# Delta rounds: a new order of the matmuls ahead of the doubling levels, and the turned values scaled by ScalarE

**Profile.** How to read it: one execution, slowest core, us unless ns; L and a number is a source line. 1 busy time by engine, 2 the same in 40 slices (tenths; PEclk the granted TensorE clock), 3 DMA queues, 4 the chain that set the end, 5 groups by cost and what they waited for, 6 DMA issues and landing times. The chain is left out here.

```text
span 783.1 us, 16579 instructions; the slowest of 8 cores (766.7 to 783.1 us)
## 1 busy us (share of the span) xinstructions
PE 695.2 (89%) x6888; PEld 535.1 (68%) x6888; DVE 437.1 (56%) x889; ACT 323.5 (41%) x733; POOL 176.6 (23%) x163
## 2 busy tenths in 40 slices
PE   4978899888988898999987789999999998878998
PEld 3757787678777786788976445555556885645765
DVE  1896787688878698333542466666663224342111
ACT  3924643356315541222221466666663212452221
POOL 1040028000830056000150123333332000331211
PEclk9979999999999999665798899999999999889999
DMA  7430200202030304022004800000000592000700
GB/s 207 125 99 3 97 15 8 104 3 110 1 110 4 97 1 148 15 87 92 1 1 153 317 1 1 1 1 2 1 1 1 164 385 121 1 1 11 291 1 7
DMA packets 12617, 54.58 MB, mean 70 GB/s; under 512 B 2496, under 2 KB 6208, under 8 KB 8320
## 3 DMA queue, kind: packets, MB, share of 16 engines
q1 hardware_dynamic: 12112, 53.19, 19.9%
q10 hardware_dynamic: 432, 0.34, 0.2%
HBM read 53.35 MB, written 0.13 MB: 68 GB/s over the span
## 5 line engine op out<-in xcount | busy, mean ns | idle before, releaser
L1724 POOL TENSOR_SCALAR room<-room 128x1601 f32<-128x1601 f32 x32 | 51.3, 1602 | 127.4 <-DVE room L1713 127.4
L1178 POOL TENSOR_TENSOR dn_R<-dn_vp,dn_ks 128x512 f32<-128x512 f32 x8 | 10.0, 1269 | 253.6 <-DVE dn_ks L1336 253.6
L765 PE MATMUL bank<-xnT,pool 128*128 128x256 f32 x256 | 65.0, 410 | 1.8 <-DVE dn_AT L1253 1.8
L1692 DVE TENSOR_REDUCE room<-bank 128x1 f32<-128x800 f32 x64 | 60.6, 987 | 10.5 <-PE bank L1551 10.2
L1551 PE MATMUL bank<-room 64*128 64x400 f32 (+1 forms) x256 | 56.9, 551 | 3.9 <-ACT room L1645 2.8
L765 PEld LDWEIGHTS bank<-xnT,pool 128*128 128x128 f32 x256 | 50.8, 204 | 11.3 <-issue 3.1
L1645 ACT ACTIVATE room<-bank,room 128x800 f32<-128x800 f32 x32 | 29.8, 933 | 55.2 <-DVE room L1695 55.2
L1020 ACT ACTIVATE pool<-bank 128x512 f32<-128x512 f32 x32 | 18.6, 593 | 80.4 <-PE bank L765 62.8
L1566 PE MATMUL bank<-ident,room 128*128 128x128 f32 x384 | 48.7, 277 | 0.4 <-DVE pool L1703 0.4
L1579 PE MATMUL bank<-pool,room 128*64 128x256 f32 (+1 forms) x364 | 45.5, 386 | 2.4 <-ACT room L1660 2.4
L1566 PEld LDWEIGHTS bank<-ident,room 128*128 128x128 f32 x384 | 45.8, 148 | 0.7 <-DVE pool L1703 0.6
(11 more groups left out here) (304 smaller groups left out, 1470.7 us busy)
## 6 DMA issues: line engine op xcount, KB each, us to landing
pool<-in_m_w SPq DMA_DIRECT2D x12, 1152.0 KB, 8.9
pool<-in_dn_w SPq DMA_DIRECT2D x3, 2048.0 KB, 8.9
pool<-in_mla_tall SPq DMA_DIRECT2D x8, 704.0 KB, 5.1
room<-in_m_w SPq DMA_DIRECT2D x4, 1152.0 KB, 29.6
pool<-in_dn_wz SPq DMA_DIRECT2D x4, 1024.0 KB, 8.5
dn_wo<-in_dn_wo SPq DMA_DIRECT2D x4, 1024.0 KB, 5.5
pool<-in_dn_w SPq DMA_DIRECT2D x2, 1024.0 KB, 12.5
room<-in_mla_turned SPq DMA_DIRECT2D x1, 1602.0 KB, 8.8
```

Of the source, the lines that this page charges most:

```text
L765: last = nc.tensor.matmul(m.bank[:, bank, SEQ * a:SEQ * a + SEQ], w[:, k, 2 * hf + a, HW * ch:HW * ch + HW], m.xnT[:, k, :], start=(k == 0 ...
L1692: nc.vector.tensor_reduce(nh[:, u % 2, half:half + 1], m.bank[:, 2 * half:2 * half + 2, 0:width], mybir.AxisListType.XY, ALU.max, negate=T ...
L1724: nc.gpsimd.tensor_scalar(prob[:, u % 2, :], prob[:, u % 2, :], rec[:, u % 2:u % 2 + 1], 1.0, ALU.mult, ALU.mult).then_inc(s_pn, 1)
```

**Starting point.**

- time, median of 3 runs: 779.39 us
- the profiled execution: its time / span of its slowest core (7): 785.03 us / 783.1 us
- spans of the eight cores: 766.7 to 783.1 us
- mean granted TensorE clock, core 7 / core 2: 0.928 / 0.951
- busy on core 7: PE, DVE, ACT, POOL: 695.2, 437.1, 323.5, 176.6 us
- the front of round 2 on core 7, first kk product to first turn: 218.50 to 234.82 us
- the front of round 3 (the last), the same: 302.98 to 320.06 us

**Computes.**

```python
HK, HV, DK, DV, K_CONV, CHUNK = (16, 32, 128, 128, 4, 64)
...
M = jnp.where(strict, bc[..., :, None] * jnp.exp(diff) * jnp.einsum('nbhtd,nbhsd->nbhts', kc, kc), 0.0)
A = jnp.where(incl, scale * jnp.exp(diff) * jnp.einsum('nbhtd,nbhsd->nbhts', qc, kc), 0.0)
Tinv = jax.scipy.linalg.solve_triangular(I + M, jnp.broadcast_to(I, M.shape), lower=True)
u0 = jnp.einsum('nbhts,nbhsd->nbhtd', Tinv, bc[..., None] * vc)
w = jnp.einsum('nbhts,nbhsd->nbhtd', Tinv, (bc * jnp.exp(G))[..., None] * kc)
...
u = u0_ - jnp.einsum('bhcd,bhde->bhce', w_, S)
o = jnp.einsum('bhts,bhse->bhte', A_, u) + jnp.einsum('bhcd,bhde->bhce', qd_, S)
S = jnp.exp(gC_)[..., None, None] * S + jnp.einsum('bhcd,bhce->bhde', kd_, u)
```

**Modification.** In the front, the transposes of v come ahead of the transpose of k, and the two row swaps are no longer side by side: PJ 0 comes ahead of the first and PJ 1 ahead of the second, then PJ 2 and 3. In the last round `folded(0)` and `folded(1)` take the places of PJ 0 and PJ 1. The scaling of the four turned groups v moves from four VectorE operations (128x512) to sixteen ScalarE activations (128x128 each), ahead of ScalarE's copies of the projections. On VectorE the kd operations go between the two x0 subtractions. The level's fillers (`FILL`) stay as they are. In the last round the second fold's first step takes the bank place of PJ 1 instead of PJ 3.

```diff
@@ -431,13 +431,14 @@
     CH = range(2 + GR)
     NCH = len(CH)
 
-    FRONT = [("kk", c) for c in range(C)] + [("qk", c) for c in range(C)] + [("k",)]
+    FRONT = [("kk", c) for c in range(C)] + [("qk", c) for c in range(C)]
+    V_ACT = 4
 
     def two(*name):
         return [name + (c, bank) for c in range(C) for bank in range(2)]
 
     PJ = [("p", ch, hf) for ch in CH for hf in range(2)]
-    FRONT += [("v", g) for g in range(4)] + [("n", c) for c in range(C)] + PJ[:2] + [("pad", 0)] + PJ[2:4]
+    FRONT += [("v", g) for g in range(4)] + [("k",), PJ[0], ("n", 0), PJ[1], ("n", 1), PJ[2], PJ[3], ("pad", 0)]
     FILL = dict(zip(range(1, TOP), PJ[4:] + [("z", 0)]))
     LEVEL_JOBS = two("y", 0)
     for l in range(1, TOP):
@@ -455,7 +456,7 @@
     assert len(RING) % 8 == 0
 
     FOLD_A = dict(enumerate([PJ[0], PJ[2]] + [FILL[l] for l in range(1, TOP)] + [("z", 1)]))
-    FOLD_B = dict(enumerate([PJ[3]] + [("pad", l) for l in range(1, TOP)] + [("z", 2), ("sr",), ("z", 3)], 1))
+    FOLD_B = dict(enumerate([PJ[1]] + [("pad", l) for l in range(1, TOP)] + [("z", 2), ("sr",), ("z", 3)], 1))
     assert list(FOLD_A) == list(range(fold.PAIRS)) and list(FOLD_B) == list(range(1, fold.STEPS))
     FOLD_READ = {job: (fold.read_a, i + 1) for i, job in FOLD_A.items()}
     FOLD_READ.update((job, (fold.read_b, i)) for i, job in FOLD_B.items())
@@ -469,7 +470,7 @@
     AHEAD = [("sq", a) for a in range(2)] + [("sr",)]
     V = [n for c in range(C) for n in [("n", h, c) for h in range(GR)] + [("w0", c)]]
     V += [("a", h, c) for c in range(C) for h in range(GR)]
-    V += [("x0", c) for c in range(C)] + [("kd", h) for h in range(GR)] + [("v", g) for g in range(4)]
+    V += [("x0", 0)] + [("kd", h) for h in range(GR)] + [("x0", 1)] + [("v", g) for g in range(V_ACT, 4)]
     V_AHEAD = ["ss"] + [("e", g) for g in range(4)]
     for l in range(1, TOP):
         V += [("t1", l, c) for c in range(C)] + [("x", l, c) for c in range(C)]
@@ -478,7 +479,7 @@
     V += [("qs", h) for h in range(GR)] + [(n, 0, h) for h in range(GR) for n in ("r2", "ms")]
     V += [("u1", h) for h in range(GR)] + [("o1", h) for h in range(GR)]
     V += [(n, 1, h) for h in range(GR) for n in ("r2", "ms")] + [("x+", q) for q in range(4)]
-    A = [("y", l, c) for l in range(TOP) for c in range(C)]
+    A = [("v", g) for g in range(V_ACT)] + [("y", l, c) for l in range(TOP) for c in range(C)]
     A.insert(A.index(("y", 4, 0)), "zs")
     A += ["yd"]
     A += [("y", TOP, c) for c in range(C)] + [("s", h) for h in range(GR)]
@@ -506,6 +507,8 @@
         n = job[0]
         if n == "k":
             return vm, ("kd", 1)
+        if n == "v" and job[1] < V_ACT:
+            return am, job
         if n in ("kk", "qk"):
             return vm, ("n" if n == "kk" else "a", GR - 1, job[1])
         if n == "n":
@@ -784,11 +787,6 @@
                             last = nc.tensor.matmul(m.bank[:, bank, P * j:P * j + P], k[:, j, P * c:P * c + P],
                                                     q[:, j, P * c:P * c + P], start=True, stop=True)
                         last.then_inc(pm.sem, 1)
-                    bank = take(("k",), e, e)
-                    for j in range(J):
-                        last = nc.tensor.transpose(m.bank[:, bank, P * j:P * j + P], k[:, j, 0:P], m.ident[:, 0, :])
-                    last.then_inc(pm.sem, 1)
-
                     for g, (h, c) in enumerate(GS):
                         bank = take(("v", g), e, e)
                         pe.wait_ge(sj.sem, sj.after(e, ("silu", 2 + h)))
@@ -796,16 +794,24 @@
                             last = nc.tensor.transpose(m.bank[:, bank, P * j:P * j + P],
                                                        ct[s][:, 2 + h, j, P * c:P * c + P], m.ident[:, 0, :])
                         last.then_inc(pm.sem, 1)
-                    for c in range(C):
+                    bank = take(("k",), e, e)
+                    for j in range(J):
+                        last = nc.tensor.transpose(m.bank[:, bank, P * j:P * j + P], k[:, j, 0:P], m.ident[:, 0, :])
+                    last.then_inc(pm.sem, 1)
+
+                    def swapped(c):
                         bank = take(("n", c), e, e)
                         pe.wait_ge(vm.sem, vm.after(e, ("w0", c)))
                         nc.tensor.matmul(m.bank[:, bank, 0:2 * PR * 32], swap[:], w0[:, c].rearrange("p m n -> p (m n)"),
                                          start=True, stop=True).then_inc(pm.sem, 1)
+                    for c in range(C):
+                        if not last_round(e):
+                            project(e + 1, PJ[c:c + 1])
+                        else:
+                            folded(c)
+                        swapped(c)
                     if not last_round(e):
-                        project(e + 1, PJ[:4])
-                    else:
-                        folded(0)
-                        folded(1)
+                        project(e + 1, PJ[2:4])
 
                 def folded(i):
                     e = ROUNDS - 1
@@ -1031,6 +1037,15 @@
                         last = nc.scalar.activation(ct[s][:, ch, j], raw[:, ch, j, 0:SEQ], ACT.Copy,
                                                     scale=cw[s][:, j, ch, 0:1])
                     last.then_inc(tj.sem, 1)
+
+                def values(e):
+                    act.wait_ge(ph.sem, ph.after(e, "nk"))
+                    for g, (h, c) in list(enumerate(GS))[:V_ACT]:
+                        act.wait_ge(pm.sem, pm.after(e, ("v", g)))
+                        for j in range(J):
+                            last = nc.scalar.activation(vp[:, h, C * j + c, :], m.bank[:, bank_of(("v", g)), P * j:P * j + P],
+                                                        ACT.Copy, scale=nk[:, C * j + c:C * j + c + 1])
+                        last.then_inc(am.sem, 1)
 
                 def project(e, s):
                     for ch in CH if first(e) else CH[:EARLY]:
@@ -1129,7 +1144,7 @@
                     turned(1)
                     if more:
                         silu(e + 1, 1 - s, 3)
-                rounds(act, lambda e, s: None, project, rest, gates_ahead)
+                rounds(act, lambda e, s: values(e), project, rest, gates_ahead)
                 for t in range(C):
                     nxt.copy(act, t)
                 nxt.wait(act, C - 1)
@@ -1252,16 +1267,19 @@
                         for h in range(GR):
                             t.tensor_tensor(AT[:, 2 * h + c], src, E[:, 2 * h + c], ALU.mult).then_inc(vm.sem, 1)
                     dve.wait_ge(gm.sem, gm.after(e, "xi"))
-                    for c in range(C):
+
+                    def swapped(c):
                         dve.wait_ge(pm.sem, pm.after(e, ("n", c)))
                         x = X[:, c].rearrange("p m t n -> p (m t) n")[:, :, 0::2]
                         src = m.bank[:, bank_of(("n", c)), 0:2 * PR * 32].rearrange("p (m n) -> p m n", n=32)
                         t.tensor_tensor(x, x, src, ALU.subtract).then_inc(vm.sem, 1)
+                    swapped(0)
                     src = bank(("k",))
                     for h in range(GR):
                         t.tensor_tensor(kd[:, h], src, E[:, 2 * h, :, P - 1:P].to_broadcast([P, 4, P]),
                                         ALU.mult).then_inc(vm.sem, 1)
-                    for g, (h, c) in enumerate(GS):
+                    swapped(1)
+                    for g, (h, c) in list(enumerate(GS))[V_ACT:]:
                         t.tensor_tensor(vp[:, h, c::C, :], bank(("v", g)), cols(nk[:, c::C]), ALU.mult).then_inc(vm.sem, 1)
 
                 def norms(e):
```

**Estimate beforehand.** TensorE was taken to bound the front, with VectorE's readings as its waits. Rounds 0 to 2 give 4.5 us and the last front about 5, sum 9.5 us; 2 us of clock added gives 768 us, range 758 to 776 us.

**Effect.** New time over old: 0.9894, so faster.

The changed kernel takes 772.68 us (median of 4 runs, 771.68 to 773.58) against 779.37 us (779.2 to 780.48) for the kernel before in the same comparison. The ratio is 0.9894 with a 95% interval of 0.9848 to 0.994, which is 4.7 to 11.8 us of 779.37. All comparisons here leave out executions in which one die ran visibly slower than the other; of the one trace that was such an execution only the cores of the other die are read.

What follows compares the result with a forecast made beforehand.

Steps and rivals of the forecast that it cites:

- The gap between the row swaps: Fronts of rounds 0 to 2: PJ 0 fills TensorE's 1.51 us wait; about 1.5 us less each, 4.5 us together.
- VectorE's relief: Fronts: VectorE loses four products, which no longer stand ahead of the turns; no separate size given.
- ScalarE's room: Fronts: ScalarE's sixteen activations, at 0.28 us each, take 4.5 us in time in which it was idle.
- The last front: Last round, first swap to first turn: waits gone and matmuls at full clock, so turns come about 5 us earlier.
- The clock: Last round's levels: a fuller front may keep the clock up, up to about 15 us on a slow core; 2 counted.
- The prediction's risk on the other side: Clock falls in an earlier round's levels too: some 14 us more, ending at 784 us; chance of slower 0.08.

**Why the prediction was right, and where a term was off.**

**The main cause is the filled wait in the four fronts.** From their first product to the first turn they took 69.9 us together before and 59.9 us after (means of 16 cores): 10.0 us less. In the first three rounds a projection fills TensorE's wait between the two row swaps. In the last one a product of a later stage does so, and the wait for VectorE's scaled values shrinks as well. A core's mean span fell by 9.4 us in these traces: levels gave another 0.5 us, tails took 1.7 us back, and the rest of the program gave 0.6 us.

**The gap between the row swaps: right.** The prediction put 1.5 us on each of rounds 0 to 2, from a wait of 1.51 us that a projection of 1.96 us fills, with 0.6 us left of the next wait, which it says shrinks although it was 0.59 us before. After, the waits are 0.15 and 0.59 us, and a front of rounds 1 and 2 at the full clock is 14.97 us instead of 16.33, 1.4 us less. With the order of the matmuls alone changed and the scaling left on VectorE, these fronts were 14.7 to 15.0 us in rounds 1 and 2. With the scaling alone moved to ScalarE they stayed at 16.7 to 17.1 us, and the kernel at 0.9985 (0.9947 to 1.0023) of its time. So in these rounds the order does all of it. The three rounds together gave 5.8 us where 4.5 us was forecast: 2.3 us in round 0 and 1.7 us in each of the others. Most of the part above 1.4 us each is clock kept inside the fronts, on which the prediction put nothing; in round 0 the projections took 8.83 us on a core before, and 7.21 us at the full clock.

**VectorE's relief: nothing in the first three rounds. ScalarE's room: right.** The prediction has the four scalings on VectorE stand ahead of the turns, without a price. In rounds 1 and 2 they held up nothing: with the scaling alone moved, the waits of 1.50 and 0.59 us and the 16.3 us of a full-clock front stayed. ScalarE's sixteen took 4.25 us of idle time where 4.5 us was estimated. The Trainium skill, "ScalarE: Activation LUTs", in its section "What ACT_TABLE_LOAD costs", gives 186 ns and 0.833 ns per element, 93 ns more for a scale by pointer, and 93 ns of overlap between neighbours: an estimate from that page is 293 ns each. Measured are 266 ns each, 4.25 us for sixteen, and the measurement decides.

**The last front: right in kind, 4.2 us instead of 5.** The prediction let the last round's turns come about 5 us earlier, with the waits gone and the matmuls at the full clock. The front fell from 17.0 to 12.8 us. Here neither part does it alone: the order alone left 16.5 us, since the second of the later stage's products (the folds) waited 1.8 to 2.0 us for VectorE's scaling, and ScalarE alone left 15.7 us, since the waits of 1.50 and 0.50 us between and behind the swaps stayed. In both cases the clock also fell inside the front, on all 8 cores and on 7 of 8, and made the matmuls behind it 1.6 to 1.7 times as long. With the waits gone a core at the full clock took 12.2 to 12.4 us; the mean is higher because on 8 of 16 cores the clock still fell in the front. No core of before kept the full clock through its last front, so how much of the 4.2 us is wait and how much clock is not shown. With those later-stage products alone put back behind both swaps, a core at the full clock took 13.7 us.

That the fronts came to 10.0 us where 9.5 us was forecast is partly luck: 1.3 us more in the first three rounds and 0.8 us less in the last.

**The clock: the term that was mis-sized.** The prediction counted 2 us of clock won in the last round's levels. Those levels went from 53.9 to 52.9 us only, on the mean of 16 cores, and all levels from 158.1 to 157.6 us; single cores of one kernel lie up to 12 us apart there, so neither step is clear of scatter. And the tails lost 1.7 us: the same output matmuls take 5.38 us instead of 3.69 us where the clock falls in them. Tails of rounds 1 and 2 over 32 us, against 31.5 us at the full clock, were 17 of 32 after and 6 of 32 before. So the clock behind the fronts is 1.2 us of loss instead of 2 us of gain. The prediction's risk on the other side was a low clock in an earlier round's levels, at some 14 us. What came was in the tails, and small.

**The total.** 768 us was forecast, 11.4 us below before; 772.7 us was measured, within the range of 758 to 776 us. On the mean of the cores the clock term makes 3.2 us of the missing 4.7 us, and the fronts were 0.5 us over. The rest is not settled more finely than the samples allow: the mean span of a core fell by 8.1 us over the executions whose cores were listed (770.0 us in 27 and 761.9 us in 4, taken apart from each other), the time by 6.7 us in the first comparison, and by 8.3 us by the ratio of 0.9894. The two halves of the change add up to less than the whole: over several executions the mean span fell by 2.8 us with the order alone and by 2.9 us with the scaling alone. The time of the slowest core ranks the variants differently from the mean span. With the last round's fold products alone put back behind both swaps the mean span was within 1 us of the changed kernel's, while the time was 778.6 us; why is open.

Why the clock falls more often in the tails after shorter fronts was not tested; the traces show only that it does. It goes with the order of the matmuls: tails of rounds 1 and 2 over 32 us were 8 of 48 with the old order (2 of 16 with the scaling alone moved), and 6 of 16 with the new order alone.

**What to carry to other kernels.**

When an engine waits between two short steps for another engine's results, put work that depends on neither between them, and check which earlier reader each moved job's buffer then waits for: here a wait of 0.59 us stayed because of the moved projection's place in the ring. Take a wait out together with the next one that it would turn into: in the last front each half of the change alone gave 0.4 to 1.3 us, and both together 4.2 us. Count clock that a fuller stretch might keep as a gain only inside that stretch: here the fronts kept some, and the tails behind them lost 1.7 us.

**What the runs showed of the hardware that was not expected.**

The clock fell in the last front even when its waits were short: on core 0 after, with no wait over 0.4 us in the 3 us ahead of it, while most matmuls there were narrow (64 columns). On 8 of 16 cores with the same program it held to the end of the front. In the last round's levels PE counts as busy for all of 20 us at a mean granted clock of 0.60 (core 2 after), so a PE that looks full in the profile can still lose its clock.

Cores that run the same program end far apart: in one execution of the changed kernel the spans go from 746.4 to 769.9 us, with mean granted clocks from 0.942 to 0.970, and from one execution to the next other cores are the slow ones.
